# Two-layer graph attention: the second layer by eight row tiles at once, with byte signs and node-major AND and XOR

**Profile.** The page is one execution under the profiler, slowest core; times in us unless marked ns, Lnnn a source line. Parts: engine busy times, 40 slices in busy tenths (PEclk is TensorE's granted clock), DMA queues, the critical chain, the costliest instruction groups (busy, mean ns, idle before and its releaser), DMA issues.

```text
span 1416.4 us, 78047 instructions
## 1 busy us (share of the span) xinstructions
PE 1356.6 (96%) x29282; PEld 1345.5 (95%) x29282; DVE 1150.7 (81%) x4217; ACT 1194.8 (84%) x1244; POOL 518.8 (37%) x1031
## 2 busy tenths in 40 slices
PE   8599999999999999999997779999999999999998
PEld 7499999999999999999997679999999999999998
DVE  2988888888998888888887787777777777777776
ACT  3687888888888888888883499999999999999994
POOL 2145655655565565556552001111111111111112
PEclk8799999999999999999998779999999999999999
DMA  8679999999999999999993210000000000000000
GB/s 184 177 128 189 199 194 205 207 200 197 198 203 197 205 200 202 202 200 201 200 190 87 83 44 8 6 7 7 7 7 7 7 7 7 7 6 6 7 7 11
DMA packets 116719, 156.21 MB, mean 110 GB/s; under 512 B 47744, under 2 KB 48128, under 8 KB 116672
## 3 DMA queue, kind: packets, MB, share of 16 engines
q0 software_dynamic: 74224, 136.09, 53.1%
q1 hardware_dynamic: 41872, 17.39, 5.0%
q10 hardware_dynamic: 576, 2.10, 0.4%
HBM read 285.48 MB, written 4.26 MB: 205 GB/s over the span
## 4 chain that ended last, share of the span: by engine, by line
PE 92%; DVE 5%; issue 2%; ACT 0%; DMA 0%; SPq 0%; POOL 0%; DVEq 0%; POOLq 0%; ACTq 0%
PE acc_steep L644 35%; PE acc_shallow L644 34%; PE pack L629 20%; PE feat L589 1%; PE turn L563 1%; PE feat L592 1%; DVE work L957 0%; DVE steep_values L867 0%; DMA a_cols<-in_L_gnn_a 0%; DVE packed_adj L860 0%; DVE adj_in L860 0%; DVE adj_in L854 0%; DVE packed_adj L854 0%; DVE late L710 0%; DVE adj_in L756 0%
## 5 line engine op out<-in xcount | busy, mean ns | idle before, releaser
L401 ACT ACTIVATE sign<-thresholds,s_row 128x2048 bf16<-128x2048 f32 x512 | 1017.2, 2000 | 68.7 <-PE pack L629 59.7
L644 PE MATMUL acc_steep<-steep_values,work 128*128 128x130 f16 x8192 | 565.6, 221 | 10.0 <-DVE work L957 8.5
L644 PE MATMUL acc_shallow<-shallow_values,work 128*128 128x130 f16 x8192 | 560.2, 220 | 3.4 <-issue 3.4
L644 PEld LDWEIGHTS acc_steep<-steep_values,work 128*128 128x128 fp8e4 x8192 | 484.7, 98 | 12.3 <-issue 9.2
L644 PEld LDWEIGHTS acc_shallow<-shallow_values,work 128*128 128x128 fp8e4 x8192 | 481.6, 97 | 3.7 <-issue 3.7
L629 PE MATMUL pack<-powers,sign 128*128 128x8 bf16 x8192 | 439.7, 166 | 9.4 <-issue 6.9
L629 PEld LDWEIGHTS pack<-powers,sign 128*128 128x128 bf16 x8192 | 386.3, 96 | 11.2 <-issue 11.1
L296 POOL DMA_DIRECT2D adj_in<-in_adj x512 | 290.2, 570 | 158.3 <-PE pack L629 95.5
L311 POOL TENSOR_SCALAR e_mid<-e_mid 128x64 f32<-128x64 f32 x128 | 76.2, 596 | 654.8 <-DVE e_mid L997 654.7
L629 PE MATMUL pack<-powers,adj_in 128*128 128x8 bf16 x4096 | 265.3, 166 | 11.1 <-DVE adj_in L756 6.3
L629 PEld LDWEIGHTS pack<-powers,adj_in 128*128 128x128 bf16 x4096 | 246.7, 96 | 10.7 <-issue 10.6
(11 more groups left out here) (173 smaller groups left out, 712.0 us busy)
## 6 DMA issues: line engine op xcount, KB each, us to landing
adj_in<-in_adj POOLq DMA_DIRECT2D x512, 256.0 KB, 7.3
thresholds<-threshold SPq DMA_DIRECT2D x16, 512.0 KB, 8.2
packed_adj<-in_x_turned ACTq DMA_DIRECT2D x4, 512.0 KB, 6.4
x_in<-in_x SPq DMA_DIRECT2D x64, 32.0 KB, 5.1
x_after_layer<-x_out SPq DMA_DIRECT2D x64, 32.0 KB, 3.9
x_in<-x_after_layer SPq DMA_DIRECT2D x64, 32.0 KB, 1.8
out_x<-x_out SPq DMA_DIRECT2D x64, 32.0 KB, 1.5
adj_in<-x_after_layer POOLq DMA_DIRECT2D x2, 512.0 KB, 8.6
```

Source lines behind the costliest of these rows:

```text
L401: nc.scalar.activation(sign[:, slot:slot + 2, :].rearrange("p a b -> p (a b)"), thresholds[:, c * CHUNK:(c + 2) * CHUNK], ACT.Sign, bias=s ...
L644: mm = pe.matmul(acc[w][:, 0:values.shape[2] * C1], work[:, w, b, :], values[:, b, :, :].rearrange("p t c -> p (t c)"), start=(b == 0), st ...
```

**Timings so far.**

| | before |
|---|---|
| median of 3 runs | 1413.44 us (1408.23 to 1415.92) |
| the profiled execution: its time, its span | 1418.09 us, 1416.4 us |
| PE busy | 1356.6 us, 96% |
| VectorE (DVE) busy | 1150.7 us, 81% |
| ScalarE (ACT) busy | 1194.8 us, 84% |
| GpSimd (POOL) busy | 518.8 us, 37% |
| chain that ended last | PE 92%, DVE 5%, issue 2% |
| mean granted TensorE clock | 0.971 |

**Computes.**

```python
def layer(x, adj, W, a, slope):               # slope 0.2 in the first layer, 0.01 in the second
    h = jnp.maximum(_layernorm(x, axis=-1), 0.0)
    Wh = h @ W                                 # (8192, 64)
    e = leaky_relu((Wh @ a1)[:, None] + (Wh @ a2)[None, :], slope)
    e = jnp.where(adj > 0, e, very_negative)   # adj: (8192, 8192) int32, the same for both layers
    return x + jax.nn.elu(softmax(e, axis=1) @ Wh)

x = layer(x, adj, W0, a0, 0.2)
x = layer(x, adj, W1, a1, 0.01)                # x: (8192, 64) float32
```

**Patch.** Only the second layer changes. It goes in eight passes, each over 8 row tiles (1024 rows) in eight groups of 8 blocks of columns. Signs are made with nodes on partitions: one ScalarE instruction for each block, 1024 thresholds of rows against one column's s as bias, written as bytes (1, 0 or -1). VectorE unpacks the words of adj for 8 tiles and 8 blocks into bytes, makes the shallow matrix by an AND with the sign bytes and the steep one by an XOR, each on half a group (128x2048 16-bit words; quarters in the first two groups). TensorE keeps a sum for each of the 8 tiles in a PSUM bank of its own, steep and shallow side by side. The packing matmuls of the layer are gone. At the end of a pass VectorE reads the 8 banks and ends 1024 rows in wide operations; GpSimd takes no part in it, and ScalarE makes one exponential. The values are scaled and cut part by part between the first groups, and the thresholds are formed earlier in the layer's start.

```diff
--- before.py
+++ after.py
...
+        slabs = [space.rearrange("p (n b c) -> p n b c", b=GB, c=ROWS * P)
+                 for space in (adj_in[:].rearrange("p a b -> p (a b)").bitcast(FP8),
+                               sign[:].rearrange("p a b -> p (a b)").bitcast(FP8),
+                               work[:].rearrange("p a b c -> p (a b c)"))]
+        steep_slabs = [slabs[0][:, n] for n in range(2)]
+        shallow_slabs = [slabs[0][:, 2], slabs[0][:, 3], slabs[2][:, 0], slabs[2][:, 1]]
+        first_shallow_slabs = [slabs[0][:, 2], slabs[1][:, 0]]
...
+        banks = [acc[0][:, 0:512], acc[1][:, 0:512], pack[0][:].rearrange("p a b -> p (a b)"),
+                 pack[1][:].rearrange("p a b -> p (a b)"), feat[0][:, 0:512], feat[1][:, 0:512],
+                 turn[0][:, 0:512], turn[1][:, 0:512]]
...
+        def pieces_of(S, g):
+            return 4 if isinstance(S, int) and S * SWEEP + g < FINE else 2
...
+        def shallow_slab(S, g):
+            if isinstance(S, int) and S * SWEEP + g < 6:
+                return first_shallow_slabs[g % 2]
+            return shallow_slabs[g % 4]
...
+                    def group_signs(S, g):
+                        if isinstance(S, int) and g < 2:
+                            pass
+                        elif isinstance(S, int) and g < 6:
+                            act.wait_ge(group_used, g - 1)
+                        else:
+                            act.wait_ge(group_used, SWEEP * S + g - 3)
+                        if isinstance(S, int) and g == 6:
+                            act.wait_ge(values_ready[0], 2 * VALUE_PARTS)
+                            act.wait_ge(values_ready[1], 2 * VALUE_PARTS)
+                            act.wait_ge(mean_summed, 2)
+                        act.nop(nofuse=True)
+                        slab = shallow_slab(S, g).bitcast(I8)
+                        for b in range(GB):
+                            nc.scalar.activation(slab[:, b, :], thresholds[:, bass.ds(S * ROWS * P, ROWS * P)],
+                                                 ACT.Sign, bias=s_row[:, g * GB + b:g * GB + b + 1]
+                                                 ).then_inc(block_signed, 1)
+
+                    def ends_of(S):
+                        act.wait_ge(ends_neg, S + 1)
+                        act.nop(nofuse=True)
+                        nc.scalar.activation(ends[:, :, 0, 0:F], ends[:, :, 0, 0:F], ACT.Exp).then_inc(ends_exp, 1)
...
+                        act.wait_ge(thr_rows_ready, 2)
+                        act.wait_ge(thr_loaded[0], 32)
+                        for g in range(SWEEP):
+                            group_signs(0, g)
+                            if narrow and g in (1, 3, 5):
+                                cuts_narrow((g + 1) // 2)
...
+                    with act.Fori(1, SUPERS) as S:
+                        for g in range(SWEEP):
+                            group_signs(S, g)
+                            if g == 5:
+                                ends_of(S - 1)
+                    ends_of(SUPERS - 1)
...
+                    def group(S, g, narrow):
+                        first, last = g == 0, g == SWEEP - 1
+                        shallow, steep = shallow_slab(S, g), steep_slabs[g % 2]
+                        values = (steep_narrow if narrow else steep_wide, shallow_values)
+                        at = (0, PARTS * C1 if narrow else WIDE_PARTS * C1)
+                        pieces = pieces_of(S, g)
+                        size = GB // pieces
+                        if isinstance(S, int) and g == 0:
+                            pe.wait_ge(opening_ready, 1)
+                        if isinstance(S, int) and g % 2 == 0:
+                            for w in range(2):
+                                pe.wait_ge(values_ready[w], VALUE_PARTS + g // 2 + 1)
+
+                        def part(r, w, b0, b1):
+                            for b in range(b0, b1):
+                                if r == 0 and b % size == 0:
+                                    pe.wait_ge((steep_made, shallow_made)[w], piece_count(S, g, b // size))
+                                    pe.nop(nofuse=True)
+                                opens = first and w == 1 and b == 0
+                                width = values[w].shape[2] * C1
+                                mm = pe.matmul(banks[r][:, 0 if opens else at[w]:at[w] + width],
+                                               (steep, shallow)[w][:, b, r * P:(r + 1) * P],
+                                               opening[:, WIDE_PARTS * C1 - at[1]:] if opens else
+                                               values[w][:, g * GB + b, :, :].rearrange("p t c -> p (t c)"),
+                                               start=opens, stop=(last and w == 0 and b == GB - 1))
+                            return mm
+
+                        spans = [(p * size, (p + 1) * size) for p in range(pieces)] if pieces > 2 else [(0, GB)]
+                        for b0, b1 in spans:
+                            for r in range(ROWS):
+                                if first and b0 == 0:
+                                    if not isinstance(S, int):
+                                        pe.wait_ge(bank_read, ROWS * S + (r + 1 - ROWS))
+                                        pe.nop(nofuse=True)
+                                    elif r == ROWS - 1:
+                                        pe.wait_ge(mean_read, 1)
+                                part(r, 1, b0, b1)
+                                mm = part(r, 0, b0, b1)
+                                if last and r < ROWS - 1:
+                                    mm.then_inc(row_done, 1)
+                        mm.then_inc(group_used, 1)
...
+                        for g in range(SWEEP):
+                            group(0, g, narrow)
+                        with pe.Fori(1, SUPERS) as S:
+                            for g in range(SWEEP):
+                                group(S, g, narrow)
...
+                    def unpack_group(S, g):
+                        if not (isinstance(S, int) and g < 2):
+                            dve.wait_ge(group_used, SWEEP * S + g - 1)
+                        dve.nop(nofuse=True)
+                        words = packed_super[:, bass.ds(S * ROWS, ROWS), g * GB:(g + 1) * GB, :]
+                        to = steep_slabs[g % 2].bitcast(U16).rearrange("p b (t w) -> p t b w", t=ROWS)
+                        for b in range(BITS // 2):
+                            shift, op = (6 - b, ALU.logical_shift_left) if b <= 6 else (1, ALU.logical_shift_right)
+                            ins = nc.vector.tensor_scalar(to[:, :, :, b * WORDS:(b + 1) * WORDS], words, shift,
+                                                          TWO_TWICE, op, ALU.bitwise_and)
+                        ins.then_inc(unpacked, 1)
+
+                    def split_piece(S, g, p):
+                        size = GB // pieces_of(S, g)
+                        here = slice(p * size, (p + 1) * size)
+                        shallow, steep = [slab[:, here, :].rearrange("p b c -> p (b c)").bitcast(U16)
+                                          for slab in (shallow_slab(S, g), steep_slabs[g % 2])]
+                        if p == 0:
+                            dve.wait_ge(unpacked, SWEEP * S + g + 1)
+                        dve.wait_ge(block_signed, GB * SWEEP * S + GB * g + (p + 1) * size)
+                        dve.nop(nofuse=True)
+                        nc.vector.tensor_tensor(shallow, shallow, steep, ALU.bitwise_and).then_inc(shallow_made, 1)
+                        dve.wait_ge(shallow_made, piece_count(S, g, p))
+                        dve.nop(nofuse=True)
+                        nc.vector.tensor_tensor(steep, steep, shallow, ALU.bitwise_xor).then_inc(steep_made, 1)
+
+                    def prepare(S, g):
+                        unpack_group(S, g)
+                        for p in range(pieces_of(S, g)):
+                            split_piece(S, g, p)
+
+                    def read_low(S, r, narrow):
+                        if r < ROWS - 1:
+                            dve.wait_ge(row_done, (ROWS - 1) * S + r + 1)
+                        else:
+                            dve.wait_ge(group_used, SWEEP * S + SWEEP)
+                        dve.nop(nofuse=True)
+                        if narrow:
+                            src = banks[r][:, 0:2 * PARTS * C1].rearrange("p (w t c) -> p w t c", w=2, t=PARTS)
+                            ins = nc.vector.tensor_scalar(ends[:, r], src[:, :, 1, :], 1.0 / LO, None, ALU.mult)
...
+                    def read_high(S, r, narrow):
+                        dve.wait_ge(low_read, ROWS * S + r + 1)
+                        dve.nop(nofuse=True)
+                        if narrow:
+                            src = banks[r][:, 0:2 * PARTS * C1].rearrange("p (w t c) -> p w t c", w=2, t=PARTS)
+                            to, of = ends[:, r], src[:, :, 0, :]
...
```

(186 more changed lines are left out.)

347 lines of the change are left out of this document (240 added, 107 removed).

**Outcome.** The kernel now needs 0.93% less time.

| | before | after |
|---|---|---|
| median time | 1413.44 us (7 runs, 1408.23 to 1417.53) | 1398.37 us (7 runs, 1395.76 to 1404.0) |
| span of the profiled execution | 1416.4 us | 1396.7 us |
| PE busy | 1356.6 us, 96% | 1279.6 us, 92% |
| VectorE busy | 1150.7 us, 81% | 1196.7 us, 86% |
| ScalarE busy | 1194.8 us, 84% | 1192.2 us, 85% |

The kernel became faster by a little under 1%: ratio 0.9907, 95% interval 0.9888 to 0.9926. That is clear of the noise, but within the 2% up to which two kernels count as the same here. By medians it is 15 us.

What follows compares the result with a forecast made beforehand. With packing gone, ScalarE and VectorE, both near 68 us, were to bound the second layer at 69 us a pass. Savings of 29 and 5 us less 10 given back made about -25: 1390 us, range 1350 to 1428.

Steps and rivals of the forecast that it cites:

- The total: 1390 us: Whole kernel: about 25 us less, from 29 less in the passes, 5 gained at the start, 10 given back at the end.
- The chances: Whole kernel against the one before: faster at 0.73, same at 0.09, slower at 0.18.
- TensorE stops being the limit; the others, near 68 us, set about 69 us a pass: Second layer: without packing TensorE needs 60 us a pass; ScalarE, VectorE and mutual waits make 69, 552 in all.
- VectorE's 58 us for eight groups and 11 for banks and rows: VectorE per pass: 7.2 us a group of unpack, AND and XOR, plus estimated bank reads and row ends, 69 us together.
- ScalarE at 67 us a pass: ScalarE in each second-layer pass: 64 signs of 1024 elements at about 1.05 us each.
- The start gains 5 us, the end gives back 10: Second layer's ends: value work moves between groups; last products follow VectorE's last split, then 1024 rows end in one piece.
- AND and XOR might cost 1.7 us each, and the kernel 1520 us: Strongest contrary case: long word operations scale with length, so VectorE needs 9.2 us a group and 85 a pass.

**Why the prediction came out nearly right, and what it missed.**

**Main cause of the outcome.** Before, TensorE set the pace of the second layer with products and packing: 9.05 us a row tile, 72.4 us for eight. With seven eighths of the layer's packing left out of the old kernel a tile fell to 8.37 us, so the packing was indeed on the path. The change takes it all away, but puts new work on VectorE and keeps ScalarE's: a pass over eight tiles takes 70.43 us. VectorE sets that: with half of the signs left out of the new kernel a pass stayed at 70.46 us. The gain in the steady part is therefore 2 us in 72.4, where TensorE alone, at 7.5 us for 128 products, could have given 12. When VectorE's gap at the start of a pass was removed, by writing its passes out without a loop, a pass took 67.07 us and ScalarE set it.

**The total: 1390 us, 24 us of gain by its terms (29 in the steady part, 5 at the start, 10 given back at the end).** The kernel took 1398.37 us, 15 less than before. The second layer's own 13.9 us are 15.7 in the steady part, 2.9 at its start and 4.7 given back at its end. So two terms promised too much, 13 and 2 us, and one feared too much, 5 us; that the gain is only some 10 us short is in part luck. The chances fit less well: the gain is under 2%, and if "same" means that, it is what the forecast gave 0.09, while its own 1390 us, 1.7% under before, would have been "same" as well.

**"TensorE stops being the limit; the others, near 68 us, set about 69 us a pass" (552 us in all, 29 less).** The direction and the engines were right. The size was off by 1.4 us a pass: the steady part gave 15.7 us, not 29 (the forecast also took a tile before at 9.08 us, 9.05 by the mean of 63). What was not priced is a gap of 3.7 us in which VectorE waits for no engine where its loop over the passes starts again. With the seven passes written out instead of looped the gap is gone, a pass takes 67.07 us and the kernel 1379.97 us instead of 1398.37. On branches the Trainium skill, page "Runtime: NRT & Kernel Launch", section "Instruction fetch mechanics", says that fetching ahead is sequential, and that a taken branch to a place outside of the two pages at hand has to fetch the page first, as a stall. The trace agrees as far as it goes: two gaps of 1.92 and 1.83 us at the loop's start, none when there is no branch back; and in or at the start of each of the twelve gaps at the six branches back a packet of 8 KB came on an instruction queue, and where the loop was entered from above there were no such gaps. That VectorE waited for just these packets is read from their times; the records don't name the engine that a packet is for.

**VectorE's 58 us for eight groups and 11 for banks and rows.** The sum of the terms was close, its parts less so. Eight unpack operations, priced by their mean duration at 8 x 0.30 = 2.4 us, take 1.71 us in a row, since durations overlap. The AND and XOR of 2048 words take 1.22 us, as forecast. One group takes 6.9 us instead of 7.2; eight are 55. Reading eight banks takes 3.5 us, and the ends of the rows most of the rest. Without the gap VectorE would have needed about 66.7 (70.43 less 3.75, an estimate), and the forecast's 69 came out near 70.4 by luck: groups priced 2.6 us too high and a gap of 3.75 us that was missing nearly cancelled.

**ScalarE at 67 us a pass.** Right: 64 signs at 1.04 us and an exponential make 67.06, and both the kernel without the loop (67.07) and the one without most of the XOR (67.06) end on that floor. It was thought that ScalarE and VectorE would also hold each other up; in the steady passes ScalarE waits about 3 us a pass at its exponential, which costs nothing while VectorE is later, and VectorE waits some 0.6 us a pass for signs.

**"The start gains 5 us, the end gives back 10."** The profiles differ by 8.7 us at the start, but 5.8 of them had come by the end of the first layer, which both kernels share; the second layer's own start gained 2.9. The end gave back 4.7 us. Its term was too large: VectorE reads each bank while TensorE works on the next tile's, so only the last bank and the row ends (from 1385.2 to 1393.4 us) come behind the products.

**"AND and XOR might cost 1.7 us each, and the kernel 1520 us."** This did not happen. VectorE handled 2048 words of 16 bits in the 1.22 us that 1024 floats take. The Trainium skill, page "VectorE: DVE Perf Modes", section "What auto-detection actually checks", says that an operation with two tensor inputs can take its doubled rate where all its tensors are 16-bit with unit steps; 1.22 us for 2048 words against 1.22 us for 1024 floats agrees.

What stays open: how the 2.9 us at the start of the layer divide (thresholds formed earlier, and values scaled between the groups, were not undone one by one), and why the first layer, the same in all these kernels, ends up to 6.4 us earlier in one profile than in another.

**What to carry to other kernels.**

Taking work from the engine that sets the pace is worth only the distance to the next one: write down the busy time per step of every engine after the change, with new operations, before pricing the gain, and price rows of like instructions by their distance from start to start, not by mean duration. When an engine is less busy than another but nobody makes it wait, look at its "issue" idle and at whether it stands where a loop starts again; the engine with the highest busy share (here ScalarE, 68.4 of 70.4 us, against VectorE's 61.3) need not be the one that sets the pace. Halving one engine's work is a cheap way to ask. And before a difference of a few us between two profiles is put down to a change, compare the end of a stage that the change left alone: here that alone made up 5.8 of 19.7 us.

**Not expected of the hardware.**

Each branch back to the start of its loop cost VectorE 3.75 us (gaps of 1.92 and 1.83 us around the first operation, each with an 8 KB packet on an instruction queue), in a loop of 125 operations and their waits; ScalarE, with 65 operations in its loop over the same passes, showed no such gap (67.06 us of signs and exponential fill a pass of 67.07).
